# Attention with a mixture of experts on one core: a low part one step later, W1's low parts by TensorE and ScalarE, a second expert's transposes inside the first's product

### What is the reference?

```python
# x: (8, 256, 128); 16 heads of 64; E=8 experts, top 2, capacity 320; W1 (E,128,512), W2 (E,512,128)
h = layernorm(x) * (1 + ca) + sa                       # ca, sa, ga, cb, sb, gb from silu(c) @ wmod
x = x + ga * attention(h, Wq, Wk, Wv, Wp, bp, rel_table)   # causal, bias by relative position
h = layernorm(x) * (1 + cb) + sb
logits = h @ Wr + br
w = softmax(top2(logits))
key_mat = where(expert == e, w, -1e30)
kv, ki = top_k(key_mat, 320)                           # each expert keeps its 320 best
xe = h[tok]
h1 = gelu(einsum('ech,ehf->ecf', xe, W1) + b1, exact)
y = einsum('ecf,efh->ech', h1, W2) + b2
out = zeros.at[tok].add(y * gate) + h
x = x + gb * layernorm(out) * gamma + beta             # gb also scales beta in the kernel's form
```

### What was edited?

- DVE makes hTk's low part one step later, behind the first two groups of that step's scores.
- ACT makes a negated identity neg_r. For each expert PE computes identity times W1 (fp32) plus neg_r times W1's high part (fp32r) into bank 6 or 7, and ACT copies the sum out as the low part; DVE's eight subtractions are gone. Five of these run in rounds 5 to 9 of the search, counted from 0, in place of the ten filler matmuls; three follow the prefix sums. ACT makes the high parts ahead of its copy of the totals, no longer behind it.
- The second expert's rows are transposed after the second of four blocks of the first expert's `first`, and ACT copies them between its second and third GELU.
- The last expert's `second` goes to bank 1, without the wait for the copy of the seventh's result; the seventh's rows are transposed in its middle, no longer behind it.

```diff
@@ -190,6 +190,7 @@
         xeT = sb("xeT", [P, 2, E // 2, 2 * CAP], f32r)
         yT = sb("yT", [P, 2, 2 * CAP])
         b2_sb = sb("b2_sb", [P, E])
+        neg_r = sb("neg_r", [P, P], f32r)
 
         slotting = ExitStack()
         lane_iota = sb("lane_iota", [P, P, NT], bf16, within=slotting)
@@ -224,6 +225,7 @@
         gates_made, st_gates, slot_gates, base_made = (
             sem("gates_made"), sem("st_gates"), sem("slot_gates"), sem("base_made"))
         w1_high, w1_low, x_high = sem("w1_high"), sem("w1_low"), sem("x_high")
+        neg_made, w1_diff = sem("neg_made"), sem("w1_diff")
         yT_copied, rows_ready = sem("yT_copied"), sem("rows_ready")
         id_set, id_made, band_made = sem("id_set"), sem("id_made"), sem("band_made")
         const_made = sem("const_made")
@@ -339,6 +341,16 @@
 
             return 7 if e < E - 1 else 0
 
+        def y_bank(e):
+
+            return 6 if e < E - 1 else 1
+
+        def w1_bank(e):
+
+            return (6, 7)[e % 2]
+
+        W1_IN_ROUND = {u: u - ROUNDS for u in range(ROUNDS, 2 * ROUNDS)}
+
         def slots_of(e):
 
             return slice(CAP * (e % 2), CAP * (e % 2 + 1))
@@ -741,15 +753,23 @@
 
             act.wait_ge(same_ready, 1)
             nc.scalar.activation(same_bf[:, :], banks[:, 2, 0:P], ACT.Copy).then_inc(same_made, 1)
+            nc.scalar.activation(neg_r[:, :], ident[:, :], ACT.Copy, scale=-1.0).then_inc(neg_made, 1)
 
             act.wait_ge(top_made, 1)
             nc.scalar.activation(rv[:, E1, :], rv[:, SPARE, :], ACT.Exp).then_inc(e1_made, 1)
-            act.wait_ge(above_ready, 1)
-            nc.scalar.activation(totals[:, 0, :], banks[:, 2, 0:P], ACT.Copy).then_inc(above_copied, 1)
-
             act.wait_ge(ld_w1, 16)
             for e in range(E):
                 nc.scalar.activation(w1_r[:, HI, e, :], w1_raw[:, e, :], ACT.Copy).then_inc(w1_high, 1)
+
+            def w1_rest(e):
+                act.wait_ge(w1_diff, e + 1)
+                nc.scalar.activation(w1_r[:, LO, e, :], banks[:, w1_bank(e), :], ACT.Copy).then_inc(w1_low, 1)
+            for e in range(ROUNDS):
+                w1_rest(e)
+            act.wait_ge(above_ready, 1)
+            nc.scalar.activation(totals[:, 0, :], banks[:, 2, 0:P], ACT.Copy).then_inc(above_copied, 1)
+            for e in range(ROUNDS, E):
+                w1_rest(e)
 
             def x_part(e):
                 act.wait_ge(x_ready, e + 1)
@@ -762,7 +782,7 @@
                 act.wait_ge(y_ready, e + 1)
                 if e >= 4 and e % 2 == 0:
                     act.wait_ge(rows_ready, e - 2)
-                nc.scalar.activation(yT[:, e // 2 % 2, slots_of(e)], banks[:, 6, 0:CAP], ACT.Identity,
+                nc.scalar.activation(yT[:, e // 2 % 2, slots_of(e)], banks[:, y_bank(e), 0:CAP], ACT.Identity,
                                      bias=b2_sb[:, e:e + 1]).then_inc(yT_copied, 1)
 
             act.wait_ge(ld_b2, 16)
@@ -779,7 +799,9 @@
                         act.wait_ge(y_ready, e - 1)
                     nc.scalar.activation(gT[:, e % 2, f, :], banks[:, 2 + f, 0:CAP], ACT.Gelu,
                                          bias=b1_sb[:, e, f:f + 1]).then_inc(gelu_done, 1)
-                if e + 1 < E:
+                    if e == 0 and f == FT // 2 - 1:
+                        x_part(1)
+                if 1 <= e < E - 1:
                     x_part(e + 1)
 
 
@@ -1027,10 +1049,21 @@
             pe.wait_ge(rows_made, 2)
             mm(banks[:, 2, 0:P], expert_row[:, :, :].rearrange("p t e -> p (t e)"),
                expert_row[:, :, :].rearrange("p t e -> p (t e)"), start=True, stop=True).then_inc(same_ready, 1)
+            def w1_difference(e):
+
+                pe.wait_ge(neg_made, 1)
+                pe.wait_ge(w1_high, e + 1)
+                if e >= 2:
+                    pe.wait_ge(w1_low, e - 1)
+                mm(banks[:, w1_bank(e), :], ident[:, :], w1_raw[:, e, :], start=True, stop=False)
+                mm(banks[:, w1_bank(e), :], neg_r[:, :], w1_r[:, HI, e, :], start=False, stop=True).then_inc(w1_diff, 1)
+
             pe.wait_ge(top_made, 1)
             keep_busy(5, 30, P)
             for u in range(2 * ROUNDS):
-                if u > 0:
+                if u in W1_IN_ROUND:
+                    w1_difference(W1_IN_ROUND[u])
+                elif u > 0:
                     keep_busy(5, 10, P)
                 for t in range(NT):
                     if t in SEARCH_PARTS:
@@ -1063,6 +1096,8 @@
             for place in (EQUAL_, RANK_):
                 last = mm(place, totals[:, 1, :], later_bf[:, :], start=False, stop=place is RANK_)
             last.then_inc(prefix_ready, 1)
+            for e in range(ROUNDS, E):
+                w1_difference(e)
 
             pe.wait_ge(val_made, 1)
             for i in range(2 * NT):
@@ -1085,23 +1120,27 @@
                     last = tr(banks[:, e % 2, (t - tiles[0]) * P:(t - tiles[0] + 1) * P], xe_sb[:, q, t, 0:C], ident[:, :])
                 last.then_inc(x_ready, 1)
 
-            def first(e):
+            def first(e, between=None):
                 pe.wait_ge(x_copied, e + 1)
                 pe.wait_ge(w1_low, e + 1)
                 for f in range(FT):
                     if e >= 1:
                         pe.wait_ge(gelu_done, FT * (e - 1) + f + 1)
+                    if between and f == FT // 2:
+                        between()
                     mm3(banks[:, 2 + f, 0:CAP], lambda a: w1_r[:, a, e, f * P:(f + 1) * P],
                         lambda a: xeT[:, a, e // 2, slots_of(e)], True, True).then_inc(f_ready, 1)
 
-            def second(e):
+            def second(e, between=None):
 
                 pe.wait_ge(ld_w2, 16)
-                if e >= 1:
+                if 1 <= e < E - 1:
                     pe.wait_ge(yT_copied, e)
                 for f in range(FT):
+                    if between and f == FT // 2:
+                        between()
                     pe.wait_ge(gelu_done, FT * e + f + 1)
-                    last = mm(banks[:, 6, 0:CAP], w2_sb[:, e, f, :], gT[:, e % 2, f, :],
+                    last = mm(banks[:, y_bank(e), 0:CAP], w2_sb[:, e, f, :], gT[:, e % 2, f, :],
                               start=f == 0, stop=f == FT - 1)
                 last.then_inc(y_ready, 1)
 
@@ -1113,16 +1152,15 @@
                     last = tr(banks[:, rows_bank(e), k * C:(k + 1) * C], yT[:, e // 2 % 2, t * P:(t + 1) * P], ident[:, :])
                 last.then_inc(rows_ready, 1)
             expert_in(0)
-            for e in range(E):
+            first(0, lambda: expert_in(1))
+            for e in range(1, E):
                 first(e)
                 if e >= 2:
                     expert_out(e - 2)
                 if e + 1 < E:
                     expert_in(e + 1)
-                if e >= 1:
-                    second(e - 1)
-            second(E - 1)
-            expert_out(E - 2)
+                second(e - 1)
+            second(E - 1, lambda: expert_out(E - 2))
             expert_out(E - 1)
 
 
@@ -1317,7 +1355,7 @@
                     dve.wait_ge(expd, 2 * HG * n + HG * (k + 1))
                     v.reciprocal(rowinv[:, r, part], rowsum[:, r, part]).then_inc(inv_made, 1)
 
-                new = at % NHG == 2 and w_at(at) < B
+                new = at % NHG == 3 and w_at(at) < B
                 par = (w_at(at) + 1) % 2
                 if LAG_S <= at < LAG_S + NHG:
                     dve.wait_ge(ld_bias[at - LAG_S], 16)
@@ -1325,6 +1363,9 @@
                     dve.wait_ge(ld_small, 16 * 5)
                 bias(0)
                 bias(1)
+                if new:
+                    dve.wait_ge(hTk_high, w + 2)
+                    low(hTk[:, par, LO, :], banks[:, AUX, 0:T], hTk[:, par, HI, :]).then_inc(hT_copied, 1)
                 ln2(at, w, 0)
                 if at % NHG == 1 and has(at, 0):
 
@@ -1414,9 +1455,6 @@
                         last = v.scalar_tensor_tensor(hn[:, 2 * b + t, :], t_[:, t, :], nw2[:, 1, t:t + 1],
                                                       mod[:, b, SB, :], op0=ALU.mult, op1=ALU.add)
                     last.then_inc(h2_last, 1)
-                if new:
-                    dve.wait_ge(hTk_high, w + 2)
-                    low(hTk[:, par, LO, :], banks[:, AUX, 0:T], hTk[:, par, HI, :]).then_inc(hT_copied, 1)
                 if at == STEPS - 1:
                     dve.wait_ge(h2T_ready, len(H2_PARTS) + 1)
                     v.tensor_copy(h2T[:, :], banks[:, H2_LAST, 0:T]).then_inc(h2T_copied, 1)
@@ -1547,11 +1585,6 @@
             link(v.tensor_copy(rank_is[:, :, 1], rank_i[:, :]))
             link(v.tensor_scalar(rank_is[:, :, 0], rank_is[:, :, 1], -1.0, 1.0, op0=ALU.mult, op1=ALU.add))
 
-
-            for e in range(E):
-                dve.wait_ge(w1_high, e + 1)
-                v.tensor_tensor(w1_r[:, LO, e, :], w1_raw[:, e, :], w1_r[:, HI, e, :].bitcast(f32),
-                                op=ALU.subtract).then_inc(w1_low, 1)
 
             def rows_in(e):
```

### What did one profiled run look like?

How to read it: one execution, slowest core, us unless ns; L and a number is a source line. 1 busy time by engine, 2 the same in 40 slices (tenths; PEclk the granted TensorE clock), 3 DMA queues, 4 the chain that set the end, 5 groups by cost and what they waited for, 6 DMA issues and landing times.

```text
span 430.5 us, 8125 instructions
## 1 busy us (share of the span) xinstructions
PE 370.5 (86%) x2577; PEld 321.0 (75%) x2577; DVE 336.8 (78%) x1310; ACT 282.7 (66%) x852; POOL 200.8 (47%) x219
## 2 busy tenths in 40 slices
PE   8988999999999999999999999998856577999200
PEld 2766799999998998999899899888755444887100
DVE  4878988899899899999999989977677783352167
ACT  3577888888888888897898798886410222655103
POOL 4052534953762673574466345355230027776500
PEclk9989999999999999999999999999959858999855
DMA  9898000000000000000000000000099104450063
GB/s 180 227 364 172 1 2 1 2 1 2 1 2 2 1 2 2 1 2 1 2 1 2 2 1 2 0 2 2 8 285 295 3 8 48 48 30 25 0 195 98
DMA packets 35274, 21.74 MB, mean 51 GB/s; under 512 B 16632, under 2 KB 32392, under 8 KB 35104
## 3 DMA queue, kind: packets, MB, share of 16 engines
q1 hardware_dynamic: 31680, 18.19, 16.0%
q0 software_dynamic: 1280, 1.67, 3.8%
q10 hardware_dynamic: 2272, 1.38, 1.1%
HBM read 16.64 MB, written 5.57 MB: 52 GB/s over the span
## 4 chain that ended last, share of the span: by engine, by line
PE 63%; DVE 16%; ACT 7%; DMA 6%; issue 3%; POOL 2%; POOLq 0%; SPq 0%; ACTq 0%; DVEq 0%
PE banks L865 15%; PE banks L867 14%; PE banks L866 14%; PE banks L906 8%; PE banks L1104 4%; ACT S L669 3%; DVE kT L1296 2%; PE banks L1038 2%; DMA wqk<-in_L_attn_Wq_dram 2%; DMA y_got<-ye_dram 1%; DVE S L1291 1%; ACT pT L682 1%; DVE pT L1296 1%; DMA mod<-mod_dram 1%; PE banks L806 1%
## 5 line engine op out<-in xcount | busy, mean ns | idle before, releaser
L554 POOL TENSOR_TENSOR S<-S,rowinv 128x512 f32<-128x512 f32 x64 | 94.0, 1469 | 125.6 <-DVE rowinv L1318 125.6
L669 ACT ACTIVATE S<-S,rowmin 128x128 f32<-128x128 f32 (+1 forms) x256 | 113.5, 447 | 36.6 <-DVE rowmin L1291 36.6
L1291 DVE CUSTOM_DVE_ANT_0 S<-banks,bias_sb 128x128 f32<-128x128 f32 (+1 forms) x256 | 75.9, 353 | 12.6 <-PE banks L867 12.6
L1296 DVE TENSOR_TENSOR pT<-banks,pT 128x512 fp32r<-128x512 f32 x96 | 65.6, 684 | 5.8 <-ACT pT L682 5.5
L906 PE MATMUL banks<-ident,S 128*128 128x128 f32 x384 | 57.7, 272 | 3.1 <-DVE pT L1296 3.1
L682 ACT ACTIVATE pT<-banks 128x512 fp32r<-128x512 f32 x96 | 56.2, 585 | 1.4 <-PE banks L906 1.4
L669 ACT ACTIVATION_READ_ACCUMULATOR S<-S,rowmin 128x1 f32 x256 | 48.9, 191 | 0.0
L906 PEld LDWEIGHTS banks<-ident,S 128*128 128x128 f32 x384 | 44.1, 140 | 4.2 <-DVE pT L1296 3.8
L1296 DVE TENSOR_TENSOR u_r<-banks,u_r 128x512 fp32r<-128x512 f32 x64 | 43.5, 679 | 3.2 <-ACT u_r L694 3.0
L1296 DVE TENSOR_TENSOR kT<-banks,kT 128x512 fp32r<-128x512 f32 x64 | 42.6, 685 | 2.3 <-ACT kT L712 1.2
L865 PE MATMUL banks<-kT,hTq 128*128 128x512 f32 x96 | 41.1, 428 | 3.5 <-DVE rowmin L1291 3.3
(11 more groups left out here) (278 smaller groups left out, 880.1 us busy)
## 6 DMA issues: line engine op xcount, KB each, us to landing
mod<-mod_dram SPq DMA_DIRECT2D x1, 2304.0 KB, 12.5
bias_sb<-band_dram SPq DMA_DIRECT2D x4, 512.0 KB, 8.1
y_got<-in_L_ffn_W_dram SPq DMA_DIRECT2D x1, 2048.0 KB, 14.6
ye_dram<-zeros SPq DMA_DIRECT2D x1, 1024.0 KB, 14.7
h_dram<-hn SPq DMA_DIRECT2D x1, 1024.0 KB, 6.7
ye_dram<-hn SPq DMA_DIRECT2D x1, 1024.0 KB, 8.8
y_got<-ye_dram ACTq DMA_DIRECT2D x2, 512.0 KB, 6.3
xr<-in_L_attn_x_dram SPq DMA_DIRECT2D x1, 768.0 KB, 8.4
```

The lines of the kernel that those rows point to most:

```text
L554: t_(part, part, rowinv[:, r, HG * k:HG * k + HG].unsqueeze(2) .to_broadcast([P, HG, hi - lo]), op=ALU.mult).then_inc(normed, 1)
L669: nc.scalar.activation(part, part, ACT.Exp, scale=-1.0, bias=rowmin[:, r, k:k + 1], accum_out=rowsum[:, r, k:k + 1]).then_inc(expd, 1)
L1291: v.tensor_tensor_reduce(out=dst, in0=src, in1=row, scale=-1.0, scalar=3e38, op0=ALU.add, op1=ALU.min, accum_out=rowmin[:, r, col:col + 1] ...
L1296: return v.tensor_tensor(dst, src, high.bitcast(f32), op=ALU.subtract)
```

### What were the times without the change?

| what | us |
|---|---|
| median of three runs | 431.92 |
| the profiled execution | 432.35 |
| its span | 430.5 |
| PE, DVE, ACT, POOL busy | 370.5, 336.8, 282.7, 200.8 |
| chain that ended last: share of PE, DVE, ACT, DMA | 63%, 16%, 7%, 6% |
| the ten rounds of the search, by the chain | 320.57 to 340.55 |
| 16 counting matmuls of a round: most rounds; rounds 6 and 7 after the first | 0.72; 0.91 and 0.94 |
| granted clock 325 to 330, 330 to 335, 335 to 340, 340 to 345, 345 to 350, 350 to 355 | 1.00, 0.84, 0.82, 0.86, 0.50, 0.61 |
| PE idle before the 32 slot matmuls of 2.68 us that start at 347.10 | 5.12 |
| 12 fp32r matmuls (320 columns) of an expert at clock 1.00 | 1.77 |
| the same of the first expert, granted clock 0.66 | 3.4 |
| DVE's wait until the last of ACT's copies for hTk's low part, all eight | 0 |
| PE's waits on DVE, 64 to 270 | 0.8 |

### What did the forecast say?

It took PE to bound attention, DVE and the count the search, and GpSimd nearly the rest from the gathers on. Gains of 0.2 + 0.8 + 3.4 = 4.4 us gave 428.0 us, range 426.3 to 430.6.

### What happened to the run time?

The changed kernel took 426.40 us (median of four runs, 425.74 to 427.88); the kernel before, run beside it, 431.65 us (429.93 to 432.51). The medians lie 5.25 us apart. The profiled execution, the longest of the four, took 427.88 us with a span of 426.1, where the one before had 430.5.

A forecast was written before the change was run, and what follows sets the result against it.

The forecast's parts named there:

- Moving that low part frees no stall; I count 0.2 us.: Attention: PE is the bound and waits for DVE only 0.8 us over 200 us, so moving hTk's low part gains 0.2 us.
- Differences of 1.1 us fit into the search; the clock holds; 0.4 us from two slow counts, 0.4 us from the slot matmuls.: Search: a 1.10 us difference fits PE's free 1.36 us before a count; full clock returns 0.4 us at each place.
- The slot matmuls' 0.4 us: After the search: slot matmuls, now at full clock, end at DVE's pace, 0.4 us earlier.
- The three late differences: After the search: the last three differences, 3.3 us, fit into 5.12 us of idleness.
- GpSimd's first gathers lose 1.4 us while DVE subtracts, and 1 us or more comes back at the first rows.: First three gathers: up to 1.65 us each against 1.00 later; without subtractions first rows land about 1 us or more earlier.
- The second expert starts without its 1.13 us wait.: Second expert's start on PE: its whole 1.13 us wait goes.
- The seventh's rows come 2 us earlier, and GpSimd's queue limits the gain.: Last experts: seventh's rows about 2 us earlier; PE's share from the gathers on exceeds 4 us, GpSimd's queue allows about 3.4.
- The other way, differences at half clock that overrun the rounds: Search: differences take 2.2 us in a 1.36 us gap, four rounds grow 0.8 us, giving 433.3 us; chance of slower 0.05.

### Why was the prediction right in its sum, and where its steps missed?

The change gained 4.1 us (ratio 0.9905, 0.9877 to 0.9932), from three places of similar size. Attention gave 1.7 us in the trace (1.2 in timed runs with that part put back), since PE is no longer held up once a batch behind hTk's low part. Taking W1's low parts off DVE gave 1.1 us in the trace and 1.8 timed. The last expert, whose scatters start sooner, gave 1.6 us in the trace and 1.3 timed. The timed figures are differences of ratios whose intervals overlap; the medians of the three kernels with a part put back stood 1.3, 1.9 and 2.3 us above the changed kernel's. The prediction said 428.0 us in a range of 426.3 to 430.6; 426.4 was measured, only 0.1 us above the lower bound. The steps one by one:

- *"Moving that low part frees no stall; I count 0.2 us."* This step failed, and it is the largest miss. The argument was that PE waited for DVE only 0.8 us over 200 us and that DVE never waited for hTk's copy. Both figures were right, but the 0.8 us were five waits of 0.15 us at one place, once in each batch, and just these the part removed. The copy's subtraction (0.42 us) stood on DVE ahead of the next scores' bias, and the scores' next matmul waited for that bias to free a bank. The starts show the full cost: from the transposes ahead of it to that matmul it was 0.75 us, in the changed kernel 0.47, and 0.36 in the other steps of a batch. The 0.28 us between are all that a batch lost: it went from 34.13 to 33.85 us, and attention from 239.88 to 238.18. With only this low part put back the three were 0.75, 34.13 and 239.91 us. The idle row shows 0.15 of the 0.28 us, since the transposes' modelled end covers the rest. The matmul still starts 0.06 us behind the fourth bias, as before, so about 0.11 us of a batch are left there.
- *Differences of 1.1 us fit into the search; the clock holds; 0.4 us from two slow counts, 0.4 us from the slot matmuls.* The first half held: a difference took 1.17 us by the chain (0.94 and 0.23), rounds stayed at 1.91 us, and no count ran at half clock. From the sixth count to the masks 0.39 us were won, and 0.32 lost again with the part put back. The first five rounds were 0.36 us shorter, since their first two counts found full clock; that is no part's gain, as they varied by as much between profiles of the same code. The slot matmuls' 0.4 us failed: from the masks to the token numbers it was 9.88 us both times. The 32 slot matmuls took 2.68 us at a granted clock of 0.50 in the kernel before, and 2.69 us at 1.00 in the kernel with hTk's low part put back: the clock did not set their time, so full clock had nothing to give. The three late differences cost nothing, as forecast.
- The logits, which the forecast left out, took 0.84 us more in the profiled execution: their 28 matmuls went from 3.03 to 3.21 us, and the six behind them took 0.65 us more. This belongs to no part of the change: with four more fillers far behind them and all else as changed, this stretch took 6.87 us, as in the kernel before. The Trainium skill, "TensorE: Matmul & The Clock Gate", section "What's actually happening", says that how many matmuls of a kernel run at the low clock differs from run to run. The traces agree: the 28 logit matmuls, the same code in all eight kernels, took 3.03 us in five profiles and 3.19, 3.21 and 3.54 in the others.
- *GpSimd's first gathers lose 1.4 us while DVE subtracts, and 1 us or more comes back at the first rows.* The mechanism was right, the size too large. The forecast of 1.4 us took 1.00 us as the undisturbed duration of all three gathers, but the first takes 1.23 us without the subtractions too, so 1.18 us were to be had. Of these, 0.74 us came back at the first rows. With only DVE's subtractions added again the three gathers went from 1.23, 1.00 and 1.00 us to 1.64, 1.27 and 1.50, the old durations, and the first rows' transposes came 0.88 us later. The Trainium skill, "SBUF — State Buffer", section "Who interferes with whom", says that a DVE instruction with two SBUF inputs contends with a GpSimd instruction that reads SBUF; the subtraction has two such inputs, and the trace agrees. That section of the Trainium skill infers further that such an instruction leaves descriptor generation alone. Here the whole issue of a gather, where GpSimd also reads its row numbers, took up to 0.5 us longer; the measurement decides.
- *The second expert starts without its 1.13 us wait.* This step failed in its size. The wait went, but PE now waited 0.48 us for that expert's gather, and of the 1.13 us 0.48 arrived at the first expert's second product. Both kernels had about 3.4 us at half clock there. With the old order put back the kernel took 426.33 us (ratio 0.9880, 0.9848 to 0.9913), no slower, as its profile met no half clock at these experts. The part is worth nothing measurable in the timed runs.
- *The seventh's rows come 2 us earlier, and GpSimd's queue limits the gain.* Right. Behind the seventh expert's second product the transposes of its rows start 3.24 us later and not 5.21, 1.97 us sooner, and 1.56 us of this reached the last scatter, since GpSimd issues its last eight scatters without a gap. With the last expert's end put back alone the stretch from the seventh's second product to the last scatter was 11.84 us instead of 10.28, and the kernel took 428.69 us.
- *The other way, differences at half clock that overrun the rounds*, did not occur: the granted clock was 1.00 from 320 to 345 us.

In the profiled execution the sum was 1.70 + 0.75 - 0.84 + 2.77 = 4.4 us, with 0.02 for the rest; the forecast was 0.2 + 0.8 + 3.4. Of the 0.75 us in the search the change gave 0.39, and of the 2.77 us behind the token numbers 0.74 came from the gathers, 0.48 from the second expert and 1.56 from the last. Attention's missing 1.5 us stood against 0.84 us that the clock took at the logits and 0.6 us too much behind the token numbers. That the total came out was luck; its shares were not right.

### What carries over to other kernels?

In a software pipeline, compare the period of a pass and the distance between two starts, and ask what small operation stands ahead of the one that frees a bank. A wait of tenths, repeated each pass, looks like nothing in a sum over 200 us, and the idle row may show only half of it. Before a faster clock is counted as a gain, look whether the same matmuls took less time where the clock was high. Work that looks free because it ends before it is needed can still slow the issue of GpSimd's gathers on the critical path. At the end of a kernel with a queue of transfers, whatever lets the next-to-last group start sooner counts until the queue has no gap left.

### What did the runs show of the hardware that was not expected?

- DVE's fp32 subtraction from SBUF to SBUF lengthened GpSimd's issues of gathers in three kernels by the same amounts, to within 0.02 us: 1.64 or 1.65, 1.27 and 1.50 us, where the five kernels without it had 1.23 or 1.24, 1.00 and 1.00.
- The 32 slot matmuls (40 columns each) took 2.68 us at a granted clock of 0.50 and 2.69 us at 1.00. The fp32r matmuls of 320 columns followed each other by 0.27 us at half clock and 0.15 us at full.
- The granted clock fell to half at the first two experts in seven of eight profiles and not in the eighth, and PE's waits there do not tell them apart: with 0.56, 1.24 and 1.13 us of idleness PE kept full clock, with 0.58 and 1.24 us it lost it, and with 0.17, 1.24 and 0.76 us too. No order of the work that was tried explains that.
